# Four attention stages with prologues written out, layer-norm statistics in two parts, and function-table loads moved to stage ends

## What was changed

In the three attentions over the context, a function `fill` per engine takes the place of the steps before block 0. TensorE projects block 0's keys straight from the resident context as its first product (behind the turning of Wk and Wv in L1a and L2a), turns the first two blocks into banks that are free then (`probsT1`, `values`), and projects values into `probsT0` ahead of the queries. VectorE aggregates the statistics of blocks 0 and 1 first and those of the other fourteen behind the value bias, ahead of the query bias. The weights are turned into four banks, each with a semaphore of its own; Wv and Wq are copied out by VectorE, Wk and Wo by ScalarE. A one-column activation at the end of the stages loads the Sqrt table, and one in `fill` the Exp table. L3f takes mean and rstd from the stage ahead of it, which has computed them from the same x, and in its fill steps VectorE normalizes x ahead of the other work of the step. Hunks left out add the same load of the Sqrt table at the end of the stages L0f, L1f and L2f, as the one shown for L3a does.

```diff
@@ -124,41 +124,53 @@
             dst[:, :, :].rearrange("p c (m n) -> p (c m) n", n=P))
 
 
+def load_table(act, g, function):
+
+    act.activation(g.early[:, :], g.eps[:, :], function)
+
+
 class LayerNorm:
 
 
 
-    def __init__(self, sec, g):
+    def __init__(self, sec, g, kept=None):
         self.g = g
         self.std, self.t1, self.t2 = sec.sb("ln_std", [P, NB]), sec.sb("ln_t1", [P, NB]), sec.sb("ln_t2", [P, NB])
         self.r0, self.rstd = sec.sb("ln_r0", [P, NB]), sec.sb("ln_rstd", [P, NB, 1])
         self.mv = sec.sb("ln_mv", [P, NB, 2])
+        if kept:
+            self.mv, self.rstd = kept
         self.xn = [sec.sb(f"xn{s}", [P, D]) for s in range(NS)]
         self.s_aggr, self.s_std, self.s_step = sec.sem("ln_aggr"), sec.sem("ln_std"), sec.sem("ln_step")
         self.s_xn = sec.per_stream("xn")
 
-    def vector_start(self, dve):
-        for b in range(NB):
+    def vector_part(self, dve, n, lo, hi):
+
+        def link(k, ins):
+            ins.then_inc(self.s_step, 1)
+            dve.wait_ge(self.s_step, 4 * n + k)
+        var, r0, t1, t2 = self.mv[:, lo:hi, 1], self.r0[:, lo:hi], self.t1[:, lo:hi], self.t2[:, lo:hi]
+        for b in range(lo, hi):
             ins = dve.bn_aggr(self.mv[:, b, :], self.g.stats[:, b, :])
         ins.then_inc(self.s_aggr, 1)
-        var = self.mv[:, :, 1]
-        dve.wait_ge(self.s_std, 1)
-        dve.reciprocal(self.r0[:, :], self.std[:, :]).then_inc(self.s_step, 1)
-
-        dve.wait_ge(self.s_step, 1)
-        dve.scalar_tensor_tensor(out=self.t1[:, :], in0=var, scalar=LN_EPS, in1=self.r0[:, :], op0=ALU.add,
-                                 op1=ALU.mult).then_inc(self.s_step, 1)
-        dve.wait_ge(self.s_step, 2)
-        dve.scalar_tensor_tensor(out=self.t2[:, :], in0=self.t1[:, :], scalar=-0.5, in1=self.r0[:, :],
-                                 op0=ALU.mult, op1=ALU.mult).then_inc(self.s_step, 1)
-        dve.wait_ge(self.s_step, 3)
-        dve.scalar_tensor_tensor(out=self.rstd[:, :, 0], in0=self.t2[:, :], scalar=1.5, in1=self.r0[:, :],
-                                 op0=ALU.add, op1=ALU.mult).then_inc(self.s_step, 1)
-        dve.wait_ge(self.s_step, 4)
+        dve.wait_ge(self.s_std, n + 1)
+        link(1, dve.reciprocal(r0, self.std[:, lo:hi]))
+
+        link(2, dve.scalar_tensor_tensor(out=t1, in0=var, scalar=LN_EPS, in1=r0, op0=ALU.add, op1=ALU.mult))
+        link(3, dve.scalar_tensor_tensor(out=t2, in0=t1, scalar=-0.5, in1=r0, op0=ALU.mult, op1=ALU.mult))
+        link(4, dve.scalar_tensor_tensor(out=self.rstd[:, lo:hi, 0], in0=t2, scalar=1.5, in1=r0,
+                                         op0=ALU.add, op1=ALU.mult))
+
+    def scalar_part(self, act, n, lo, hi):
+        act.wait_ge(self.s_aggr, n + 1)
+        act.activation(self.std[:, lo:hi], self.mv[:, lo:hi, 1], ACT.Sqrt, bias=self.g.eps[:, 0:1]
+                       ).then_inc(self.s_std, 1)
+
+    def vector_start(self, dve):
+        self.vector_part(dve, 0, 0, NB)
 
     def scalar_start(self, act):
-        act.wait_ge(self.s_aggr, 1)
-        act.activation(self.std[:, :], self.mv[:, :, 1], ACT.Sqrt, bias=self.g.eps[:, 0:1]).then_inc(self.s_std, 1)
+        self.scalar_part(act, 0, 0, NB)
 
     def vector_norm(self, dve, s, b):
         dve.tensor_scalar(self.xn[s][:, :], self.g.x[:, b, :], self.mv[:, b, 0:1], self.rstd[:, b, :],
@@ -299,6 +311,8 @@
                     act.wait_ge(s_ps, n + 1)
                     act.copy(g.ctxT[:, n, :, :], flat[n % 8][:, 0:D]
                              .rearrange("p (c t) -> p c t", c=DC)).then_inc(s_sb, 1)
+                act.wait_ge(s_const, 6)
+                load_table(act, g, ACT.Sqrt)
 
             @block.tensor
             def _(pe):
@@ -386,9 +400,10 @@
 
     sec = Section(nc, name)
     pruned = kind == PRUNED
+    first_step = 2 if kind == MIXED else 0
     LAG = 2 if pruned else 1
     with sec:
-        ln = LayerNorm(sec, g)
+        ln = LayerNorm(sec, g, (g.kept_mv, g.kept_rstd) if kind == MIXED else None)
         S = [sec.ps(f"scores{j}", [P, BANK]) for j in range(NJ)]
         T = [sec.ps(f"probsT{n}", [P, BANK]) for n in range(2)]
         F, G = sec.ps("projected", [P, BANK]), sec.ps("values", [P, BANK])
@@ -410,7 +425,17 @@
              "exp", "probsT_ps", "values_and_recips", "recip", "recip_wide", "recipT", "out", "y", "bo_added", "x_done"))
         s_pt = [sec.per_stream(f"probsT{j}_") for j in range(NJ)]
         s_set = sec.sem("padding_set")
-        turn_w = Turned(sec, S, turned) if turned else None
+        if turned:
+            s_w_ps, s_w = ({k: sec.sem(f"{n}_{k}") for k in turned} for n in ("turned_ps", "turned"))
+            turned_in = dict(zip(("Wk", "Wv", "Wq", "Wo"), S))
+
+        def w_turned(eng, k):
+            if turned:
+                eng.wait_ge(s_w[k], 1)
+
+        def take_turned(copy, eng, k):
+            eng.wait_ge(s_w_ps[k], 1)
+            copy(w[k][:, :, :], turned_in[k][:, :].rearrange("p (c n) -> p c n", c=DC)).then_inc(s_w[k], 1)
         if pruned:
             vp = sbs("vp", [P, NH // 2, 4, DH])
             rlz = sbs("rlz", [P, NJ, P])
@@ -459,6 +484,7 @@
                     new, cur = st.at(2), st.at(0)
                     if new:
                         if cur:
+                            sp.wait_ge(s_ctx[cur.s], 16 * cur.v)
                             sp.wait_ge(s_v_ps[cur.s], cur.v)
                         sp.dma_start(ctxT[new.s][:, :, :], g.ctxT[:, new.b, :, :]).then_inc(s_ctx[new.s], 16)
                 if kind != MIXED and not later:
@@ -503,10 +529,6 @@
             @block.tensor
             def _(pe):
                 arrived(pe, g, *needs)
-                if turn_w:
-                    turn_w.tensor(pe, g.ident)
-                    turn_w.wait(pe)
-                pe.wait_ge(s_set, SETS)
 
                 def turn_x(q):
                     pe.wait_ge(ln.s_xn[q.s], q.v)
@@ -515,9 +537,12 @@
                         pe.wait_ge(s_v[before.s], before.v)
                     elif nearer:
                         pe.wait_ge(s_xT[nearer.s], nearer.v)
+                    turn_x_into(F, q.s)
+
+                def turn_x_into(bank, s):
                     for c in range(DC):
-                        mm = pe.transpose(F[:, c * P:c * P + P], ln.xn[q.s][:, c * P:c * P + P], g.ident[:, :])
-                    mm.then_inc(s_xT_ps[q.s], 1)
+                        mm = pe.transpose(bank[:, c * P:c * P + P], ln.xn[s][:, c * P:c * P + P], g.ident[:, :])
+                    mm.then_inc(s_xT_ps[s], 1)
 
                 def project(W, inp):
                     for m in range(DC):
@@ -661,13 +686,42 @@
                         piece(last, project_out)
                         piece(cur, turn_probs, 2)
                         piece(nxt, project_v)
-                sweep(pe, step)
+                def turn_weight(k):
+                    for m, src in enumerate(turned[k]):
+                        mm = pe.transpose(turned_in[k][:, m * P:m * P + P], src, g.ident[:, :])
+                    mm.then_inc(s_w_ps[k], 1)
+
+                def fill():
+                    if turned:
+                        turn_weight("Wk")
+                        turn_weight("Wv")
+                    w_turned(pe, "Wk")
+                    project(w["Wk"], g.ctxT[:, 0]).then_inc(s_k_ps[0], 1)
+                    for s, bank in ((0, T[1]), (1, G)):
+                        pe.wait_ge(ln.s_xn[s], 1)
+                        turn_x_into(bank, s)
+                    if turned:
+                        turn_weight("Wq")
+                    w_turned(pe, "Wv")
+                    for c in range(DC):
+                        mm = pe.matmul(T[0][:, 0:D], g.ctxT[:, 0, c, :], w["Wv"][:, c, :],
+                                       start=(c == 0), stop=(c == DC - 1))
+                    mm.then_inc(s_v_ps[0], 1)
+                    w_turned(pe, "Wq")
+                    pe.wait_ge(s_k[0], 1)
+                    pe.wait_ge(s_xT[0], 1)
+                    project(w["Wq"], xT[0]).then_inc(s_q_ps[0], 1)
+                    if turned:
+                        turn_weight("Wo")
+                        for k in ("Wq", "Wo"):
+                            w_turned(pe, k)
+                if kind != MIXED:
+                    fill()
+                pe.wait_ge(s_set, SETS)
+                sweep(pe, step, ahead=first_step)
 
             @block.scalar
             def _(act):
-                ln.scalar_start(act)
-                if turn_w:
-                    turn_w.scalar(act)
 
                 def exp(q, j):
                     act.wait_ge(s_mx[q.s], q.nth(j))
@@ -685,6 +739,20 @@
                 def copy_x(q):
                     act.wait_ge(s_xT_ps[q.s], q.v)
                     act.copy(xT[q.s][:, :, :], two(F[:, 0:D])).then_inc(s_xT[q.s], 1)
+
+                def fill():
+                    ln.scalar_part(act, 0, 0, NS)
+                    if turned:
+                        take_turned(act.copy, act, "Wk")
```

(54 more changed lines are left out.)

## What the kernel has to compute

```python
def _layernorm(x, axis=-1, eps=1e-05):
    m = jnp.mean(x, axis=axis, keepdims=True)
    v = jnp.var(x, axis=axis, keepdims=True)
    return (x - m) / jnp.sqrt(v + eps)

def _L0_xattn_ref(q, k, v, Wq, bq, Wk, bk, Wv, bv, Wo, bo):
    ...
    qh = split_heads(q @ Wq + bq)
    kh = split_heads(k @ Wk + bk)
    vh = split_heads(v @ Wv + bv)
    scores = jnp.einsum('bhqd,bhkd->bhqk', qh, kh) / jnp.sqrt(jnp.float32(Hd))
    probs = jax.nn.softmax(scores, axis=-1)
    ctx = jnp.einsum('bhqk,bhkd->bhqd', probs, vh)
    out = ctx.transpose(0, 2, 1, 3).reshape(B, S, D)
    return out @ Wo + bo
# L1 and L2 attention use q @ Wq.T and so on for all four weights;
# L3_ffn takes Wq, Wk, Wv per block as a mixture of two experts, and keys and values from x itself
x = x + _L0_xattn_ref(_layernorm(x), ctx_1024, ctx_1024, ...)
x = x + _L0_ffn_ref(_layernorm(x), ...)
x = x + _L1_xattn_ref(_layernorm(x), ctx_1024, ctx_1024, ...)
x = x + _L1_ffn_ref(_layernorm(x), ...)
x = x + _L2_xattn_ref(_layernorm(x), ctx_1024, ctx_1024, mask, ...)
x = x + _L2_ffn_ref(_layernorm(x), ...)
x = x + _L3_xattn_ref(_layernorm(x), ctx_1024, ...)
x = x + _L3_ffn_ref(_layernorm(x), ...)
```

## The kernel as it stood

| what | value |
|---|---|
| median of 3 executions | 1340.75 us (1338.74 to 1341.14) |
| profiled execution, its own time | 1341.27 us |
| its span | 1339.6 us, 28,328 instructions |
| busy share of the span | PE 79%, PE weight loads 64%, DVE 70%, ACT 57%, POOL 17% |
| table loads on ACT | 23 in all, 1283 ns each |

### Profiler output for the unedited kernel

One profiled execution on the slowest core, in us unless ns is written; L12 is line 12 of the kernel. 1 busy time (PEld: TensorE's weight loads), 2 busy tenths in 40 slices (PEclk: granted clock), 3 DMA queues, 4 the chain that ended last, 5 costly groups with the idle time before them and its releaser, 6 DMA issues. The chain is left out here.

```text
span 1339.6 us, 28328 instructions
## 1 busy us (share of the span) xinstructions
PE 1058.0 (79%) x9218; PEld 862.1 (64%) x9218; DVE 942.7 (70%) x2613; ACT 761.9 (57%) x2799; POOL 224.7 (17%) x326
## 2 busy tenths in 40 slices
PE   3999946568999823556999978999988775598885
PEld 2788843246888612445677758999977675366664
DVE  3688877755888667774677755666657984489994
ACT  1688865657888626775677762121213331488884
POOL 1233200012222101001223210000002220233431
PEclk7799968758999956776999988999998886599998
DMA  6231000000000000002322000000000000000001
GB/s 216 63 110 53 15 1 0 0 9 13 17 12 16 2 0 1 0 0 82 74 71 71 12 1 1 0 0 0 1 16 17 16 16 1 0 2 1 0 0 64
DMA packets 44421, 32.58 MB, mean 24 GB/s; under 512 B 16184, under 2 KB 43456, under 8 KB 44352
## 3 DMA queue, kind: packets, MB, share of 16 engines
q1 hardware_dynamic: 44352, 31.72, 7.8%
HBM read 23.32 MB, written 2.10 MB: 19 GB/s over the span
## 5 line engine op out<-in xcount | busy, mean ns | idle before, releaser
L680 ACT ACTIVATE L1a_pr<-L1a_scores,L1a_nm 128x128 f32<-128x128 f32 x256 | 93.1, 417 | 4.2 <-DVE L1a_nm L738 3.5
L680 ACT ACTIVATE L2a_pr<-L2a_scores,L2a_nm 128x128 f32<-128x128 f32 x256 | 90.8, 393 | 5.4 <-DVE L2a_nm L738 5.4
L680 ACT ACTIVATE L0a_pr<-L0a_scores,L0a_nm 128x128 f32<-128x128 f32 x256 | 90.8, 393 | 3.8 <-DVE L0a_nm L738 3.8
L680 ACT ACTIVATE L3f_pr<-L3f_scores,L3f_nm 128x128 f32<-128x128 f32 x256 | 90.5, 403 | 3.3 <-DVE L3f_nm L738 3.3
L680 ACT ACTIVATION_READ_ACCUMULATOR L1a_pr<-L1a_scores,L1a_nm 128x1 f32 x256 | 65.3, 255 | 0.0
L680 ACT ACTIVATION_READ_ACCUMULATOR L3f_pr<-L3f_scores,L3f_nm 128x1 f32 x256 | 62.4, 244 | 0.0
L1533 PE MATMUL L2f_inner<-L2f_taT,L2f_loraBT 128*128 128x128 f32 x512 | 59.6, 275 | 0.0
L1596 ACT COPY L2f_xTb<-L2f_xT 128x256 f32<-128x256 f32 x16 | 6.4, 406 | 93.5 <-PE L2f_inner L1522 93.5
L738 DVE TENSOR_REDUCE L2a_nm<-L2a_scores 128x4 f32<-128x512 f32 x64 | 42.2, 683 | 24.4 <-PE L2a_scores L570 24.4
L680 ACT ACTIVATION_READ_ACCUMULATOR L2a_pr<-L2a_scores,L2a_nm 128x1 f32 x256 | 59.3, 231 | 0.0
L1522 PEld LDWEIGHTS L2f_inner<-L2f_xTb,L2f_wiT 128*128 128x128 f32 x512 | 58.8, 193 | 0.4
(11 more groups left out here) (524 smaller groups left out, 3182.8 us busy)
## 6 DMA issues: line engine op xcount, KB each, us to landing
setup_ctx_nat<-in_ctx SPq DMA_DIRECT2D x4, 512.0 KB, 5.5
x_all<-in_x SPq DMA_DIRECT2D x1, 2048.0 KB, 12.4
L0a_ctxT<-ctxT_all SPq DMA_DIRECT2D x16, 128.0 KB, 2.0
L_ffn_w<-in_L_ffn_w SPq DMA_DIRECT2D x2, 1024.0 KB, 6.1
L1a_ctxT<-ctxT_all SPq DMA_DIRECT2D x16, 128.0 KB, 2.0
L2a_ctxT<-ctxT_all SPq DMA_DIRECT2D x16, 128.0 KB, 2.0
L3a_mem<-in_ctx SPq DMA_DIRECT2D x16, 128.0 KB, 2.0
out<-x_all SPq DMA_DIRECT2D x1, 2048.0 KB, 7.5
```

Source lines behind the costliest of these rows:

```text
L680: ex = act.activation(pr[q.s][:, j, h, :], S[j][:, h * P:h * P + P], ACT.Exp, bias=nm[q.s][:, j, h:h + 1], scale=-1.0, accum_out=ls[q.s][: ...
```

## A guess before measuring

Attention stages open at TensorE's 1.2 GHz, bounded by waits, not work. Gains of 5.8 + 5.6 + 4.3 + 5.7 + 2.6 = 24.0 us, less 1.5 us for handoffs, gave 1318.3 us, range 1311 to 1326.

## Measured

The edit saved 2.5% of the run time.

The changed kernel takes 1306.8 us (1306.78 to 1309.14) against 1339.8 us before (1338.74 to 1341.14): a ratio of 0.9753 with a 95% interval of 0.9741 to 0.9765, so 33.0 us less. The profiled execution took 1306.78 us.

The account below looks back on a forecast made before the run.

Parts of the forecast that it names:

- 12.9 us for the order: Three context attentions: the new order of products and statistics is worth 5.0 + 4.4 + 3.5 us.
- The prologues run at 1.2 GHz: Each of the four attention stages opens with a serial stretch at TensorE's lower level, bounded by waits; large products 2.08 us.
- First context attention, L0a: Scores start 8.7 us after the opening instead of 13.65, saving 5.0 us; hidden table load counts 0.8: 5.8 us.
- L1a and L2a: L1a's scores 11.9 us after the opening, Wo's copy behind the Exp load: 5.6 us with hidden load; L2a 4.3 us.
- The last stage: L3f: own statistics (2.45 us) go, key product some 2 us sooner beyond that, one 1.28 us load disappears: 5.7 us.
- The two Sqrt loads of L0f and L3g: Two more stages have a Sqrt load that stands behind the aggregation; moving it saves 2.6 us.
- The loads in the context attentions: Table load of 1.28 us ahead of the exponentials is hidden: 0.8 us counted in L0a; L1a's 4.4 us becomes 5.6.
- 1.5 us taken off for handoffs: Allowance for new handoffs, 1.5 us subtracted from the summed gain of 24.0 us.
- The forecast's way to a slower kernel: Statistics' second part, ahead of the query bias, eats each start's gain; first steps stay at 1.2 GHz longer: 1345 us; slower 0.02.

## Review

### Why the prediction was right in its direction and wrong in its size

The main cause: the change removed waits of the prologues, and it also let TensorE reach 2.4 GHz within them. The second effect was not in the prediction. When products that nobody reads (dead products) were put into TensorE's waits in the four prologues, and nothing was removed, the kernel before went from 1341.0 to 1325.4 us. With the old order of products and statistics put back in the three context attentions the changed kernel took 1326.1 us, 19.3 us more, where the forecast had some 12.9 us for the order. With dead products on both sides the new order was worth 7.0 us by the medians, and 10.9 us by the spans of the profiled executions, the fastest of the one kernel and the slowest of the other. So, by this comparison, some 8 to 12 us of the 19.3 are TensorE's level and not waits. The split is not exact: the dead products overrun some waits, and against the forecast's own 12.9 us for the order at the lower level it would be 6.4 us.

The forecast was 1318.3 us with a range from 1311 to 1326, starting from 1340.75 us; measured were 1306.8 us, against 1339.8 us before. So the gain was 33.0 us where 22.5 us were forecast. Point by point:

- **The prologues run at 1.2 GHz:** true before the change: in the first 22 us of L0a the granted clock was 0.50, and a key product took 2.08 us. The forecast then kept 2.08 us for each large product of the new order too. This is the step that failed. In the changed kernel L0a's value and query products took 1.91 and 1.38 us, in L1a 1.03 and 1.16 us, and L1a's scores 1.15 us instead of 2.09. What TensorE did before the rise: in L0a it worked from the opening at 22.9 us without a recorded wait until 28.8 us, where it had been idle from the opening to 27.0 us before. The Trainium skill (TensorE: Matmul & The Clock Gate, What's actually happening) has it that the throttled state is the default and activity releases it; the run with added products agrees, 15.6 us faster with more work.
- **First context attention, L0a:** 5.8 us forecast for a sooner start and a table load hidden behind it; the scores of block 1 came 7.96 us sooner after the opening. The first scores, 5.0 us forecast, came 5.65 us sooner, and the first exponential 7.6 us sooner (10.48 us after the opening against 18.08).
- **L1a and L2a:** 5.6 and 4.3 us forecast, 9.69 and 7.92 us measured at the same place. Here the first scores were put 11.9 us after L1a's opening and stood at 9.4 us. The forecast's mechanism held: Wo's copy behind the Exp load was the last thing they waited for. The value and query products ahead of it were half as long. L2a opened with TensorE at the upper level already in this trace and at the lower one before, with the same last products and the same wait of 2.31 us ahead of it, and so has the highest clock of the four, 0.84. What decides the level there is not shown, so that part of the gain may be luck.
- **The last stage:** 5.7 us forecast for statistics taken over from the stage ahead, a sooner key product and one load less. With its own statistics and its old order put back, the kernel took 1313.0 us, 6.2 us more, so this term was right within a microsecond. The trace has 7.45 us at block 1's scores; 1.0 us of that came with the old order too, where TensorE rose to the upper level sooner.
- **The two Sqrt loads of L0f and L3g:** 2.6 us forecast. L0f's square root comes 16.4 us after the last scores of L0a instead of 17.7, and L3g's square root follows L3a's by 117.6 us instead of 119.0: 2.7 us. Right.
- **The loads in the context attentions** were undersized. All loads ahead of time together were worth 9.7 us (1316.5 us without them), where the forecast's terms give some 5 us. Up to block 1's scores the excess stands in L0a and L2a (3.2 and 3.0 us for a load of 1.28 us), with a lower granted clock in both; in L2a part of it is made up again later. That the clock causes it was not isolated. The Trainium skill (ScalarE activation tables: per-element evaluation and per-set limits, What a function is on this engine) puts two functions of different sets one load of 1283 ns apart, and every load in the trace has that length; what it costs the kernel was not its length.
- **1.5 us taken off for handoffs** did not show up to block 1's scores in any stage. Up to there the four stages gain 33.0 us, with the two Sqrt loads 35.7 us, and the span became 34.5 us shorter, so about 1.2 us were lost further behind; where, and by what, is not shown.
- **The forecast's way to a slower kernel**, that the second part of the statistics eats the gain while TensorE stays at the lower level longer, gave 1345 us and was wrong in sum. A piece of it is visible: that part stands between the value bias and the query bias, TensorE is idle for 2.1 us in L0a while it runs (the statistics start at 28.05 us, the query bias behind them at 30.34, the scores at 30.87), and the next products are slow again (scores 1.56 us, key product 2.08 us). Filling that wait and the other gaps with dead products took the changed kernel from 1306.8 to 1299.8 us. Statistics in one part were not tried.

The order, the early loads and the last stage's part, each undone alone, sum to 19.3 + 9.7 + 6.2 = 35.2 us, against 33.0 us for all of them, or 34.2 us against the 1341.0 us that the kernel before took beside those runs, so they share 1 to 2 us, which is little more than the scatter of the medians.

### What to carry to other kernels

When a stage's prologue runs at TensorE's lower level, don't price a reordering with the durations of before: work out whether TensorE will be busy without gaps from the opening, and give the forecast a second sum with the products at half their length. A cheap experiment tells the two apart: put products that nobody reads into the waits; if the kernel gets faster, the level is a cost of its own. And a load or a wait that delays TensorE may cost more than its own length, as the loads here did: 9.7 us where some 5 us were counted.

### What the hardware showed that was not expected

- Adding matmuls made a kernel 15.6 us faster (1341.0 to 1325.4 us), and a second one, the changed kernel with the old order of products, 19.3 us faster (1326.1 to 1306.8 us).
- The rise can be lost soon: TensorE's granted clock was 1.00 in its idle stretch of 2.1 us in L0a's prologue and 0.58 in the 4 us behind it, where the first scores took 1.56 us and the key product 2.08 us, though the query product before the wait had been at 1.38 us. With 1.73 us of dead products in that wait they took 1.15 and 1.16 us. In L1a a wait of 2.4 us was followed by scores at 1.15 us, and the products slowed down only behind the next wait, of 1.9 us (a key product of 1.91 us). So the length of one wait alone does not say when the level falls.
- The same order of work can open at either level: L2a's first turned weight took 1.09 us in four executions that were profiled and 0.63 us in four others, each time behind the same last products of L1f and 2.31 us of idle TensorE.
- A float32 product of 128x256 is two records in the trace and takes 0.6 us at the upper level; eight of them in a row, begun at the lower level, took 5.62 us.
